# Expert results scaled by their gate and added to the output in memory by the GpSimd DMA queue

### Which function is being tuned?

```python
def _L0_ffn_ref(x, W_gate, b_gate, W1, b1, W2, b2):
    B, T, d = x.shape
    xf = x.reshape(-1, d)
    scores = xf @ W_gate + b_gate
    topk_val, topk_idx = jax.lax.top_k(scores, TOP_K)          # TOP_K = 2 of 8
    onehot = jax.nn.one_hot(topk_idx, N_EXPERTS, dtype=xf.dtype)
    w = jnp.einsum('nk,nke->ne', topk_val, onehot)
    h = jax.nn.relu(jnp.einsum('nd,edh->neh', xf, W1) + b1)
    y = jnp.einsum('neh,ehd->ned', h, W2) + b2
    out = jnp.einsum('ned,ne->nd', y, w)
    return out.reshape(B, T, d)
h = _L0_tok_ref(...)                                           # embedding, (16, 128, 256)
h = h + _L0_attn_ref(_layernorm(h, axis=-1), ...)
h = h + _L0_ffn_ref(_layernorm(h, axis=-1), ...)
return h
```

### What was edited?

x_rows gets a gate beside the token number in each row, so that each of a token's two rows carries its own; the normalised row is therefore written twice in SBUF. h is written to out during the attention part and at the start of the slots. A slot's result is scaled by the gate on ScalarE, VectorE adds the bias times the gate, and GpSimd's indirect DMA adds the rows to out in memory. The rows of one expert never have a token in common, those of two experts may; so a slot waits for the landing of the one or two slots before it where these belong to another expert, with counts that come from a table read into GpSimd's registers. Result buffers go from four to three, slot input buffers from four to six. Reading back and mixing are gone.

```diff
-XBUF, YBUF, TBUF, CBUF, RBUF = 4, 4, 8, 8, 2
+ROUTE_STEPS, CHOSEN_STEPS, TABLE_STEPS, ORDER_STEPS = 9, 2, 12, 3
+XBUF, YBUF, TBUF, RBUF = 6, 3, 8, 2
...
-    y_rows = nc.dram_tensor("y_rows", (TOPK * TOKENS, D), F32).ap()
+    out_rows = out.rearrange("t p d -> (t p) d")
...
+        def added(n, slots):
+            return 1 + len(range(n, slots, YBUF))
...
+            def attention_rows(p):
+                sp.wait_ge(residual_added, p + 1)
+                sp.dma_start(out.rearrange("t p d -> p t d")[:, 2 * p:2 * p + 2],
+                             h[:, 2 * p:2 * p + 2, :]).then_inc(rows_kept, 16)
+            for p in range(YBUF, PAIRS - 2):
+                attention_rows(p)
...
             write_padding(sp, 0, 4)
+            attention_rows(PAIRS - 2)
...
-                sp.wait_ge(slot_transposed, s - XBUF + 1)
-                sp.wait_ge(to_row_ready, s - XBUF + 1)
+                sp.wait_ge(slot_out_ready, s - XBUF + 1)
                 load_slot(row, n)
...
+            attention_rows(PAIRS - 1)
...
-                sp.wait_ge(slot_sent[n], 16 * len(range(n, SLOTS, YBUF)))
-            back = y_rows.rearrange("(k t p) d -> t p k d", k=TOPK, p=P)
-            for t in range(SEQS):
-                n = t % CBUF
-                if t >= CBUF:
-                    sp.wait_ge(mixed, 2 * (t - CBUF + 2 - t % 2))
-                sp.dma_start(coming[:, n], back[t]).then_inc(outputs_in[n], 16)
+                sp.wait_ge(out_added[n], 16 * added(n, SLOTS))
...
+                if p < YBUF:
+                    pool.wait_ge(residual_added, p + 1)
+                    nc.gpsimd.dma_start(out.rearrange("t p d -> p t d")[:, 2 * p:2 * p + 2],
+                                        h[:, 2 * p:2 * p + 2, :]).then_inc(out_added[p], 16)
                 pool.wait_ge(dest_ready, p + 1)
                 pool.wait_ge(x2_ready, 2 * (p + 1))
                 for t in (2 * p, 2 * p + 1):
                     for k in range(TOPK):
                         nc.gpsimd.indirect_dma_start(
                             out=x_rows, out_offset=bass.IndirectOffsetOnAxis(ap=dest[:, t, k:k + 1], axis=0),
-                            in_=rows[:, t % (2 * RBUF), :], in_offset=None).then_inc(rows_sent[p % RBUF], 16)
...
-                    out=y_rows, out_offset=bass.IndirectOffsetOnAxis(ap=to_row[:, t:t + 1], axis=0),
-                    in_=slot_y[:, n, :], in_offset=None, bounds_check=TOPK * TOKENS - 1,
-                    oob_is_err=False).then_inc(slot_sent[n], 16)
+                    out=out_rows, out_offset=bass.IndirectOffsetOnAxis(ap=to_row[:, t:t + 1], axis=0),
+                    in_=slot_y[:, n, :], in_offset=None, bounds_check=TOKENS - 1, oob_is_err=False,
+                    compute_op=ALU.add).then_inc(out_added[n], 16)
+            pool.wait_ge(rows_kept, 16 * (PAIRS - YBUF))
+            for n in range(YBUF):
+                pool.wait_ge(out_added[n], 16 * added(n, 0))
+            pool.wait_ge(order_steps, ORDER_STEPS)
             for s in range(SLOTS):
+                earlier = [pool.value_load(slot_wait[0:1, s, l:l + 1], min_val=16 * added(YBUF - 1, 0),
+                                           max_val=16 * added(0, SLOTS)) for l in range(YBUF - 1)]
+                pool.wait_ge(to_row_ready, s + 1)
                 pool.wait_ge(slot_out_ready, s + 1)
-                pool.wait_ge(to_row_ready, s + 1)
+                for l in range(1, YBUF):
+                    if s >= l:
+                        pool.wait_ge(out_added[(s - l) % YBUF], earlier[l - 1])
                 send(s % YBUF, s % TBUF)
...
-                    pe.wait_ge(slot_out_ready, s - 1)
+                    pe.wait_ge(slot_scaled, s - 1)
...
-                    nc.scalar.activation(rows[:, 2 * (p % RBUF) + a, 0:D], h[:, 2 * p + a, :], ACT.Identity,
+                    nc.scalar.activation(rows[:, 2 * (p % RBUF) + a, :, 0:D], bc(h[:, 2 * p + a, :], TOPK, 1), ACT.Identity,
                                          bias=nmr3[:, a:a + 1], scale=rstd3[:, a:a + 1]).then_inc(x2_ready, 1)
...
+            def scaled(s):
+                act.wait_ge(down_ready, s + 1)
+                if s >= YBUF:
+                    act.wait_ge(out_added[s % YBUF], 16 * added(s % YBUF, s))
+                nc.scalar.activation(slot_y[:, s % YBUF, :], ps[:, 6 + s % 2, 0:D], ACT.Copy,
+                                     scale=slot_x[:, s % XBUF, D + 1:D + 2]).then_inc(slot_scaled, 1)
             for s in range(2):
                 rows_high(s, s, reused=False)
-            for s in range(2):
-                rows_high(s + 2, s)
-                hidden_high(s, s, reused=False)
-            whole = SLOTS - 2 - SLOTS % 2
-            with act.Fori(2, whole, 2) as s:
-                for b in range(2):
-                    rows_high(s + b + 2, b)
-                    hidden_high(s + b, b)
-            for s in range(whole, SLOTS):
+            for s in range(SLOTS):
                 if s + 2 < SLOTS:
                     rows_high(s + 2, s % 2)
-                hidden_high(s, s % 2)
-            for t in range(0, SEQS, 2):
-                act.wait_ge(mixed, 2 * (t + 2))
-                act.dma_start(out.rearrange("t p d -> p t d")[:, t:t + 2], h[:, t:t + 2, :]).then_inc(out_written, 16)
-            act.wait_ge(out_written, 16 * PAIRS)
+                hidden_high(s, s % 2, reused=s >= 2)
+                if s >= 1:
+                    scaled(s - 1)
+            scaled(SLOTS - 1)
...
-                V.tensor_copy(rows[:, r:r + 2, D], cf[:, C_TOK + 2 * p:C_TOK + 2 * p + 2]).then_inc(route_steps, 1)
-                V.tensor_copy(rows[:, r:r + 2, D + 1], topi[:, :, 0]).then_inc(route_steps, 1)
+                V.tensor_copy(rows[:, r:r + 2, :, D], bc(cf[:, C_TOK + 2 * p:C_TOK + 2 * p + 2], TOPK, 2)
+                              ).then_inc(route_steps, 1)
+                V.tensor_copy(rows[:, r:r + 2, :, D + 1], top[:, 2 * p:2 * p + 2, 0:TOPK]).then_inc(route_steps, 1)
...
+            for l in range(1, YBUF):
+                V.tensor_scalar(wait_f[:, :, l - 1], slot_0[:], float(l), 16.0, ALU.is_lt, ALU.mult).then_inc(order_steps, 1)
+            dve.wait_ge(order_steps, YBUF - 1)
+            V.tensor_tensor(slot_wait[:], wait_f[:], cf[:, C_WAIT:C_WAIT + SLOTS * (YBUF - 1)].rearrange(
+                "p (s l) -> p s l", l=YBUF - 1), ALU.add).then_inc(order_steps, 1)
...
-                    V.tensor_tensor(second[:, n:n + 1], slot_x[:, m % XBUF, D + 1:D + 2], slot_e[:, bass.ds(m, 1)],
-                                    ALU.not_equal).then_inc(second_ready, 1)
+                    V.tensor_copy(to_row[:, n:n + 1], slot_x[:, m % XBUF, D:D + 1]).then_inc(to_row_ready, 1)
...
-                    dve.wait_ge(second_ready, m + 1)
-                    V.scalar_tensor_tensor(to_row[:, n:n + 1], second[:, n:n + 1], float(TOKENS),
-                                           slot_x[:, m % XBUF, D:D + 1], ALU.mult, ALU.add).then_inc(to_row_ready, 1)
...
-                    dve.wait_ge(down_ready, m + 1)
-                    if m >= YBUF:
-                        dve.wait_ge(slot_sent[m % YBUF], 16 * (m // YBUF))
-                    V.tensor_tensor(slot_y[:, m % YBUF, :], ps[:, 6 + m % 2, 0:D], b2_f[:, bass.ds(column(m), D)],
-                                    ALU.add).then_inc(slot_out_ready, 1)
+                    dve.wait_ge(slot_scaled, m + 1)
+                    V.scalar_tensor_tensor(slot_y[:, m % YBUF, :], b2_f[:, bass.ds(column(m), D)],
+                                           slot_x[:, m % XBUF, D + 1:D + 2], slot_y[:, m % YBUF, :], ALU.mult,
+                                           ALU.add).then_inc(slot_out_ready, 1)
                 if s >= -1:
                     column.fetch(s + 1 + AHEAD, s + 2 + AHEAD)
-            for t in range(0, SEQS, 2):
-                for k in range(TOPK):
-                    for u in (t, t + 1):
-                        if k == 0:
-                            dve.wait_ge(outputs_in[u % CBUF], 16 * (u // CBUF + 1))
-                        else:
-                            dve.wait_ge(mixed, 2 * t + 1 + u - t)
-                        V.scalar_tensor_tensor(h[:, u, :], coming[:, u % CBUF, k, :], top[:, u, k:k + 1], h[:, u, :],
-                                               ALU.mult, ALU.add).then_inc(mixed, 1)
...
+    waits = [16 * (1 + len(range((s - l) % YBUF, max(s - l, 0), YBUF)))
+             for s in range(SLOTS) for l in range(1, YBUF)]
+    cf[:, C_WAIT:C_WAIT + len(waits)] = waits
```

More of the change, by code:

```diff
@@ L38 @@
 LN_STEPS, NORM_STEPS, ROPE_STEPS, STAGE_STEPS = 14, 4, 3, 3
-ROUTE_STEPS, CHOSEN_STEPS, TABLE_STEPS = 9, 2, 12
-XBUF, YBUF, TBUF, CBUF, RBUF = 4, 4, 8, 8, 2
+ROUTE_STEPS, CHOSEN_STEPS, TABLE_STEPS, ORDER_STEPS = 9, 2, 12, 3
+XBUF, YBUF, TBUF, RBUF = 6, 3, 8, 2
 POS = [(0, 2), (2, 4), (4, 8), (8, 12), (12, SEQS)]
@@ L53 @@
 C_CS = C_TOK + SEQS
-C_WIDTH = C_CS + P
+C_WAIT = C_CS + P
+C_WIDTH = C_WAIT + SLOTS * (YBUF - 1)
 B_ID, B_BEFORE, B_ONES, B_MASK = 0, 128, 256, 384
@@ L97, in attention_moe_program @@
```

(16 more changed lines are left out.)

### Where does the old version spend its time?

One profiled execution on the slowest core, in us unless ns is written; L12 is line 12 of the kernel. 1 busy time (PEld: TensorE's weight loads), 2 busy tenths in 40 slices (PEclk: granted clock), 3 DMA queues, 4 the chain that ended last, 5 costly groups with the idle time before them and its releaser, 6 DMA issues.

```text
span 350.0 us, 5730 instructions
## 1 busy us (share of the span) xinstructions
PE 233.0 (67%) x1394; PEld 164.5 (47%) x1394; DVE 208.1 (59%) x737; ACT 130.7 (37%) x263; POOL 141.0 (40%) x137
## 2 busy tenths in 40 slices
PE   0003369695979799697889875321999999999000
PEld 0002133253536364363646355220899999998000
DVE  0036656354694848759363332465688888888285
ACT  1024136355554726665473632100333334333000
POOL 3768475784406051240503132172045454545200
PEclk9999859787887969898796986555799999999755
DMA  5993874252301010010100053045235454552497
GB/s 167 324 262 50 229 194 60 38 69 31 45 4 60 0 47 15 1 62 1 62 0 31 30 182 120 0 138 153 61 107 150 132 142 106 138 126 71 115 347 266
DMA packets 30652, 36.18 MB, mean 103 GB/s; under 512 B 3998, under 2 KB 28320, under 8 KB 30368
## 3 DMA queue, kind: packets, MB, share of 16 engines
q1 hardware_dynamic: 18240, 19.20, 18.7%
q0 software_dynamic: 8016, 12.63, 15.5%
q10 hardware_dynamic: 4368, 4.02, 3.5%
HBM read 23.33 MB, written 13.42 MB: 105 GB/s over the span
## 4 chain that ended last, share of the span: by engine, by line
PE 49%; DVE 13%; issue 12%; DMA 10%; ACT 7%; POOL 6%; SPq 1%; POOLq 0%; DVEq 0%; ACTq 0%
PE ps L615 7%; PE ps L464 6%; PE ps L465 5%; PE ps L466 5%; PE ps L592 5%; DMA raw<-y_rows 4%; PE ps L677 3%; PE ps L511 3%; PE ps L513 3%; PE ps L698 2%; DMA h<-w_pos 2%; ACT prob L752 2%; POOL h L354 2%; PE ps L541 2%; POOL x_rows L400 2%
## 5 line engine op out<-in xcount | busy, mean ns | idle before, releaser
L446 POOL DMA_INDIRECT y_rows<-yd,to_row x39 | 38.2, 980 | 49.5 <-DVE yd L1252 47.4
L400 POOL DMA_INDIRECT x_rows<-rows,dest x32 | 32.4, 1011 | 46.9 <-DVE dest L1108 39.6
L752 ACT ACTIVATE prob<-ps,rn 128x512 f32<-128x512 f32 x64 | 38.6, 686 | 12.6 <-PE ps L513 12.6
L373 POOL TENSOR_TENSOR rstd<-var_e,half 128x2 f32<-128x2 f32 x16 | 13.3, 831 | 56.0 <-DVE var_e L966 51.5
L740 ACT ACTIVATE xT_hi<-ps 128x256 fp32r<-128x256 f32 x39 | 15.0, 386 | 42.4 <-PE ps L677 42.4
L354 POOL DMA_INDIRECT h<-w_word,widx x16 | 25.5, 1591 | 10.1 <-DMA h<-w_pos 6.3
L474 PE MATMUL ps<-cf,xn 128*128 128x128 f32 x32 | 6.4, 336 | 34.0 <-ACT xn L768 31.4
L354 POOL DMA_INDIRECT h<-w_seg,sidx x16 | 26.4, 1648 | 4.5 <-issue 4.3
L464 PE MATMUL ps<-w_hi,xT_hi 128*128 x78 | 26.1, 334 | 0.5 <-ACT xT_hi L740 0.5
L592 PE MATMUL ps<-wp,yT 128*128 128x256 f32 x64 | 25.8, 576 | 0.0
L930 DVE BATCH_NORM_STATS2 bn<-h 128x6 f32<-128x256 f32 x32 | 12.0, 418 | 22.6 <-DMA h<-w_seg,sidx 22.3
(11 more groups left out here) (124 smaller groups left out, 582.2 us busy)
## 6 DMA issues: line engine op xcount, KB each, us to landing
qst<-x_rows SPq DMA_DIRECT2D x39, 129.0 KB, 2.3
raw<-w SPq DMA_DIRECT2D x4, 1024.0 KB, 13.7
raw<-y_rows SPq DMA_DIRECT2D x16, 256.0 KB, 5.9
prob<-b SPq DMA_DIRECT2D x2, 1024.0 KB, 6.3
out<-h ACTq DMA_DIRECT2D x8, 256.0 KB, 5.5
h<-w_pos SPq DMA_DIRECT2D x3, 512.0 KB, 11.5
x_rows<-pad_rows ACTq DMA_DIRECT2D x1, 903.0 KB, 10.9
y_rows<-yd,to_row POOLq DMA_INDIRECT x39, 3.3
```

Source lines behind the costliest of these rows:

```text
L400: nc.gpsimd.indirect_dma_start(out=x_rows, out_offset=bass.IndirectOffsetOnAxis(ap=dest[:, t, k:k + 1], axis=0), in_=rows[:, t % (2 * RBUF ...
L446: nc.gpsimd.indirect_dma_start(out=y_rows, out_offset=bass.IndirectOffsetOnAxis(ap=to_row[:, t:t + 1], axis=0), in_=slot_y[:, n, :], in_of ...
L752: nc.scalar.activation(prob[:, a, g, :], bank(S_BANK + g), ACT.Exp, scale=rn[:, p % 2, c:c + 1]).then_inc(probs_ready, 1)
```

### How fast was the old version?

| | |
|---|---|
| time, median of 3 runs | 352.01 us (351.35 to 352.35) |
| the profiled execution's own time | 351.77 us |
| span of that execution in the profile | 350.0 us |
| busy share of the span: PE / DVE / ACT / POOL | 67% / 59% / 37% / 40% |
| scatters of expert results (L446, POOL) | 39, of 0.98 us each, from 253.0 us to 325.1 us |
| scatters of rows to the experts (L400, POOL) | 32, the last at 236.5 us |

### What did the forecast say?

TensorE was taken to bound the expert slots, one in about 1.86 us, with a tail after them. Removed tail, row doubling and stalls at expert changes gave 352.0 - 18 + 1.5 + 10 = 345.5 us; predicted 345 us, 333 to 358 us.

### What happened to the run time?

Change in run time: +4.6%.

The kernel after the change took 367.11 us (median of 4 runs, 366.49 to 368.63) against 351.68 us for the kernel before, run beside it: a ratio of 1.0462 with a 95% interval of 1.0394 to 1.053. It is slower by some 15 to 16 us. Its profiled execution has a span of 364.9 us against 350.0 us, which is 14.9 us more.

The account below looks back on a forecast made before the run.

Parts of the forecast that it names:

- the removed tail: After the last scatter: reading back and last output gone, last adding send landing at 329.6 us, 18 us less.
- The steady slots: Expert slots: three result buffers held 5.6 us just suffice for three 1.86 us slots; GpSimd's 1.56 us issue also just fits.
- A change of expert: Seven changes: ScalarE waits for the buffer and holds up TensorE, some 2 us each, 14 us in all, 10 us likeliest.
- the cut from 14 to 10: Stalls at changes: 10 us likeliest, as adding might be as quick as plain scatter and half-filled last slots land earlier.
- the send was to start 4.5 us after the one before: At each change of expert the send waits for the previous landing, starting 4.5 us after that send, not 1.9.
- Slack: At each change of expert, about 0.7 us comes off TensorE's hold-up, leaving some 2 us a change.
- Doubling the rows in the attention part: Row doubling on ScalarE, mostly hidden but bare in the last two pairs, costs an estimated 1.5 us.
- The slower way that I priced at 359 us: Adding lands after over 5 us, three buffers bound every slot at some 2.1 us besides stalls; slower overall had chance 0.26.

### Why was the prediction wrong?

I predicted 345 us, 333 to 358 us, and gave a slower kernel 0.26. The kernel took 367.11 us against 351.68 us.

The main cause of the slower kernel: at each change of expert GpSimd may not start the next adding send until the last one has landed. The change makes eight such intervals, of 4.46 us instead of 1.90 us, 20.5 us in all, more than the 15.6 us that the removed tail gave back; against the kernel without the waits it is 15.1 us net. With the waits taken away (every token given separate rows in memory for its two choices, the sum of the two left out) the kernel took 351.08 us, 0.6% less than before the change; with every slot made to wait it took 453.8 us. A page of the Trainium skill, "DMA: Bandwidth & Descriptors", section "Rules for kernel authors", says that an accumulating DMA reads its destination and writes it later with nothing holding the bytes in between, and that one has to wait for the earlier DMA's semaphore. No run here shows lost additions, but this is the wait that is paid for, at one landing each time.

Against the prediction the waits are the smaller miss. From the first send to the last it was 72.1 us before the change, 85.1 us with the change but without the waits, and 100.3 us with them. That is 13.0 us where the prediction had nothing, and 15.1 us where it had 10.

Step by step:

- The steady slots were to cost nothing: a result buffer is held for 1.1 + 4.5 = 5.6 us, exactly three slots of 1.86 us, so three buffers just suffice, and GpSimd's work just fits as well. This is the step that failed by most. The slots lost 13.0 us without any wait at a change of expert. The scaling started 2.0 us before the send and not 1.1 us, the landing took 3.8 us in the median and up to 5.1 us, and three slots of 1.90 us give 5.7 us: 5.8 us of holding in the median, and up to 7.1 us. Without the waits ScalarE still waited 15.5 us for result buffers. I had also not looked at the slot inputs. Their rows hold the gate, so each is now held until the slot's result is done, not only until it is transposed, and with six of them TensorE waited 6.8 us for loads. With a seventh those waits vanished and the kernel without the waits at changes took 347.64 us instead of 351.08 us. The issue took 1.55 us, as I had read from the adding gathers. With plain scatters in place of the additions the sends spanned 76.5 us instead of 85.1 us, so 8.6 of the 13.0 us belong to adding in memory; the other 4.4 us are not taken apart.
- A change of expert was to cost about 2 us of TensorE's time, seven times, 14 us, of which I took 10 us as likeliest. The mechanism was right: send after landing, ScalarE held at a full result buffer, TensorE behind it. So was the price: the waits cost 15.1 us for eight changes, 1.9 us each. The eighth is the change into the slots without rows, which also wait. What failed here is the cut from 14 to 10, for quick landings and part-filled slots.
- At a change the send was to start 4.5 us after the one before. It was 4.46 us, and that is luck: the landing was quicker, 3.50 us after the start in the mean of the eight, but 0.96 us passed between a landing and the next send, and I had counted nothing for it.
- Slack was to take up some 0.7 us a change. By the sends, the eight intervals lost 18.9 us against the kernel without the waits (4.46 us for 2.09 us), and the other thirty gave back 3.8 us (2.15 us for 2.28 us), about 0.5 us a change. Little can be made up, since GpSimd's shortest interval is 1.85 us and a slot before took 1.90 us.
- The removed tail was to be worth 18 us. It was worth 15.6 us. I let the adding send land after 4.5 us and the kernel end as soon after it as it had after its last output before. The span ended 9.3 us after the start of the last send, and what filled that time was a DRAIN of 9.26 us on GpSimd's queue. The kernel before had one of 9.65 us, hidden under the tail that was removed.
- Doubling the rows in the attention part was to cost 1.5 us. The first send came 2.4 us later. Size about right; in the other kernels with this front it came at 254.4 to 258.8 us, so a single profile doesn't fix it closer.
- The slower way that I priced at 359 us came near in number and not in kind. It had additions that land after more than 5 us bound every slot at 2.1 us, 0.25 us too much, besides the stalls. The thirty intervals were 0.25 us too long, but the landing was 3.8 us in the median, and slot inputs and result buffers shared the loss. The kernel came out 8 us above that price mostly because of the eight long intervals (20.5 us, not 14) and of the end (15.6 us, not 18).

### What carries over to other kernels?

A chain of transfers in which each must see the last one landed costs the whole landing plus the way back to the issuing engine (4.5 us here against 1.9 us), and little of it is made up later where the issuing engine has hardly any slack (3.8 of 18.9 us here); count how many such links the actual data makes, dummy slots included. Where several resources are each worked out to "just fit" into the period, expect that together they do not (here 85.1 us of slots for 72.1 us, with no waits between slots), read the time that a buffer is held from the trace of a like chain, and ask for every buffer whether the change lengthens the time it is held. Registers loaded by the engine that is already the closest to the limit cost as much as work on it. Before a tail is removed, look in the trace for what it hides, such as an engine's closing DRAIN.

### What did the runs show of the hardware?

- An indirect DMA with addition held GpSimd for 1.55 us when it scattered 128 rows of 1 KB into memory and for 1.56 us when it gathered them into SBUF. The scatter without addition held it for 0.98 us.
- A send that had to wait for an earlier one's landing started 0.92 to 0.98 us after it at the eight changes of expert.
- A register load on GpSimd's sequencer cost about 0.4 us for each slot once sends were back to back: the shortest interval went from 1.85 us with two loads to 2.25 us with three.
- A DRAIN on GpSimd's queue closes the program's block. It took 9.24 to 9.41 us in the seven kernels that end with a send, with addition or without, though the last send carries no rows, and 9.65 us in the kernel before. In the seven the span ended 9.2 to 9.5 us after the start of the last send; in the kernel before, whose DRAIN was over some 16 us earlier, the span ended 2.2 us after the last output had been written (350.0 - 347.8). The shortest landing of an adding send was 2.7 us. The page "DMA: Bandwidth & Descriptors" of the Trainium skill, section "Anatomy of one DMA — SWDGE (gpsimd) path", gives a fixed cost of about 2.0 us plus the bytes at 436 GB/s, by which, as an estimate, an empty transfer would be done after 2 us; the minimum here is 2.7 us, counted from the start of the issue. So the landing explains neither the DRAIN's length nor the end of the span; what the DRAIN does in its 9 us is open, as no run here varies it.
